# A transformer block with attention and an expert, on eight cores: merged input transfers and an earlier own h1

## The diff under test

Norm1's weights are fetched in one transfer with x's second pair of tiles. The first half of Q's weights comes with the first half of K's, the first half of V's with the second half of K's, and the second half of Q's with the second half of V's. So seven transfers behind the second pair of x become three, and each user waits for the whole of the transfer that holds its part. TensorE issues 9 dummy matmuls ahead of the modulation where there were 11. VectorE makes the own tile's h1 before it norms tiles 2 and 3. ScalarE makes the first part of K's high weights between the two halves of `h1hi`. TensorE does two of the four Q products ahead of the transposes of tiles 2 and 3.

```diff
@@ -31,7 +31,7 @@
 EPS = 1e-5
 Y_EARLY = 4
 
-WARM = {"inputs": 11, "modulation": 2, "h1": 1, "expert's norm": 2, "expert's row": 2}
+WARM = {"inputs": 9, "modulation": 2, "h1": 1, "expert's norm": 2, "expert's row": 2}
 
 
 R_COND, R_NORM, R_FB1, R_EB1 = 0, 1, 7, 15
@@ -78,8 +78,8 @@
     return slice(2 * k * P, 2 * (k + 1) * P)
 
 
-BLOCKS = {"x0": COLS + 2 * D, "x1": 2 * D, "nw1": 2 * D, "wq0": HALF, "wk0": HALF, "wv0": HALF, "wq1": HALF, "wk1": HALF,
-          "wv1": HALF, "context": CTX + 2 * INNER, "cross": INNER + 4 * D, "outs": 2 * PAIRS * D, "fw1": 2 * DFF, "ffn": 3 * DFF}
+BLOCKS = {"x0": COLS + 2 * D, "x1": 4 * D, "wqk": 2 * HALF, "wvk": 2 * HALF, "wqv": 2 * HALF,
+          "context": CTX + 2 * INNER, "cross": INNER + 4 * D, "outs": 2 * PAIRS * D, "fw1": 2 * DFF, "ffn": 3 * DFF}
 
 
 def block_program(nc, a, out):
@@ -97,11 +97,12 @@
 
 
         ident, half, warm = sb("ident", P, P), sb("half", P, QT), sb("warm", P, 7)
-        early, x1, nw1 = sb("early", P, COLS + 2 * D), sb("x1", P, 2 * D), sb("nw1", P, 2 * D)
+        early, x1 = sb("early", P, COLS + 2 * D), sb("x1", P, 4 * D)
+        nw1 = x1[:, 2 * D:4 * D]
         cols = early[:, 0:COLS]
         x = [early[:, COLS:COLS + D], early[:, COLS + D:COLS + 2 * D], x1[:, 0:D], x1[:, D:2 * D]]
-        wq, wk = sb("wq", P, 2, HALF), sb("wk", P, 2, HALF)
-        wv = sb("wv", P, 2, HALF)
+        wqk, wvk, wqv = sb("wqk", P, 2, HALF), sb("wvk", P, 2, HALF), sb("wqv", P, 2, HALF)
+        wq, wk, wv = [wqk[:, 0, :], wqv[:, 0, :]], [wqk[:, 1, :], wvk[:, 1, :]], [wvk[:, 0, :], wqv[:, 1, :]]
         context = sb("context", P, CTX + 2 * INNER)
         ctxT, wk2, wv2 = context[:, 0:CTX], context[:, CTX:CTX + INNER], context[:, CTX + INNER:CTX + 2 * INNER]
         cross = sb("cross", P, INNER + 4 * D)
@@ -181,8 +182,9 @@
 
 
         x_in = [sem("x_in0"), sem("x_in1")]
-        nw1_in, spread_in = sem("nw1_in"), sem("spread_in")
-        wq_in, wk_in, wv_in = [sem("wq_in0"), sem("wq_in1")], [sem("wk_in0"), sem("wk_in1")], [sem("wv_in0"), sem("wv_in1")]
+        spread_in = sem("spread_in")
+        wqk_in, wvk_in, wqv_in = sem("wqk_in"), sem("wvk_in"), sem("wqv_in")
+        wq_in, wk_in, wv_in = [wqk_in, wqv_in], [wqk_in, wvk_in], [wvk_in, wqv_in]
         context_in, cross_in, outs_in = sem("context_in"), sem("cross_in"), sem("outs_in")
         fw1_in, ffn_in, stored = sem("fw1_in"), sem("ffn_in"), sem("stored")
 
@@ -269,11 +271,9 @@
         def _(sp):
             sp.dma_start(early[:, :], piece("x0")).then_inc(x_in[0], 16)
             sp.dma_start(x1[:, :], piece("x1")).then_inc(x_in[1], 16)
-            sp.dma_start(nw1[:, :], piece("nw1")).then_inc(nw1_in, 16)
-            for j in range(2):
-                sp.dma_start(wq[:, j], piece(f"wq{j}")).then_inc(wq_in[j], 16)
-                sp.dma_start(wk[:, j], piece(f"wk{j}")).then_inc(wk_in[j], 16)
-                sp.dma_start(wv[:, j], piece(f"wv{j}")).then_inc(wv_in[j], 16)
+            sp.dma_start(wqk[:, :, :].rearrange("p w c -> p (w c)"), piece("wqk")).then_inc(wqk_in, 16)
+            sp.dma_start(wvk[:, :, :].rearrange("p w c -> p (w c)"), piece("wvk")).then_inc(wvk_in, 16)
+            sp.dma_start(wqv[:, :, :].rearrange("p w c -> p (w c)"), piece("wqv")).then_inc(wqv_in, 16)
             sp.dma_start(context[:, :], piece("context")).then_inc(context_in, 16)
             sp.dma_start(cross[:, :], piece("cross")).then_inc(cross_in, 16)
             sp.dma_start(spread[:, :, :].rearrange("p v d -> p (v d)"), a["spread"].to_broadcast([P, 6 * D])).then_inc(spread_in, 16)
@@ -300,12 +300,12 @@
                                         ALU.pow).then_inc(rstd_done, 1)
 
             def low_part(lo, w, hi, lo_done, j, columns):
-                nc.gpsimd.tensor_tensor(lo[:, j, columns], w[:, j, columns], hi[:, j, columns].bitcast(F32), ALU.subtract).then_inc(lo_done, 1)
+                nc.gpsimd.tensor_tensor(lo[:, j, columns], w[j][:, columns], hi[:, j, columns].bitcast(F32), ALU.subtract).then_inc(lo_done, 1)
 
             def split_weights(landed, count, hi, lo, w, hi_done, lo_done, j):
 
                 pool.wait_ge(landed, 16)
-                nc.gpsimd.tensor_copy(hi[:, j, :], w[:, j, :]).then_inc(hi_done, 1)
+                nc.gpsimd.tensor_copy(hi[:, j, :], w[j]).then_inc(hi_done, 1)
                 pool.wait_ge(hi_done, count)
                 low_part(lo, w, hi, lo_done, j, slice(0, HALF))
 
@@ -417,9 +417,8 @@
                 act.wait_ge(turned, k + 1)
                 nc.scalar.activation(h1hi[:, two_tiles(k)], h1_ps[k][:, 0:2 * P], ACT.Identity, bias=mod[:, 0, 1:2],
                                      scale=mod[:, 0, 0:1]).then_inc(h1_hi, 1)
-            act.wait_ge(wk_in[0], 16)
-            for k in range(2):
-                nc.scalar.copy(wkhi[:, 0, two_tiles(k)], wk[:, 0, two_tiles(k)]).then_inc(wk_act, 1)
+                act.wait_ge(wk_in[0], 16)
+                nc.scalar.copy(wkhi[:, 0, two_tiles(k)], wk[0][:, two_tiles(k)]).then_inc(wk_act, 1)
             high_unit(("Q", 0))
             high_unit(("K", 0))
             high_unit(("K", 1))
@@ -596,12 +595,14 @@
                 dve.wait_ge(x_in[k], 16)
                 statistics(N_X + 2 * k, x[2 * k:2 * k + 2], 2)
                 add_eps(N_X + 2 * k, 2, 1.0 + EPS, EPS * EPS)
-            for t in range(QT):
-                apply_norm(t // 2, N_X + t, n[:, t, :], x[t])
-
+            for t in (0, 1):
+                apply_norm(0, N_X + t, n[:, t, :], x[t])
             dve.wait_ge(own_turned, 1)
             dve.wait_ge(mod0_set, 2)
             modulate(h1T[:, 0:P], own_ps[:, 0:P], 0, h1_done)
+            for t in (2, 3):
+                apply_norm(1, N_X + t, n[:, t, :], x[t])
+
             dve.wait_ge(h1_hi, 1)
             modulate(h1T[:, P:2 * P], h1_ps[0][:, P:2 * P], 0, h1_done)
             low_h1(0)
@@ -775,7 +776,7 @@
                 pe.wait_ge(wq_in[i], 16)
                 pe.wait_ge(h1_done, 1)
                 w = slice(c * P, (c + 1) * P)
-                return mm(unit_bank["Q", i][:, w], wq[:, i, w], h1T[:, 0:P], start=True, stop=True)
+                return mm(unit_bank["Q", i][:, w], wq[i][:, w], h1T[:, 0:P], start=True, stop=True)
 
             def context_times(w, ps, first, count):
 
@@ -907,15 +908,19 @@
 
             keep_clock(s_ps[1], WARM["inputs"])
             pe.wait_ge(x_in[0], 16)
-            pe.wait_ge(nw1_in, 16)
+            pe.wait_ge(x_in[1], 16)
             modulation(0).then_inc(mod_ps, 1)
             keep_clock(s_ps[1], WARM["modulation"])
             pe.wait_ge(ident_done, 1)
             turn(n[:, 0, :], own_ps[:, 0:P], 1).then_inc(own_turned, 1)
             turn_rows(0).then_inc(turned, 1)
             keep_clock(s_ps[1], WARM["h1"])
+            for c in range(2):
+                queries(0, c)
             turn_rows(1).then_inc(turned, 1)
-            do_unit(("Q", 0))
+            for c in range(2, 4):
+                last = queries(0, c)
+            last.then_inc(unit_done, 1)
 
             for i in (0, 1, 2):
                 keys_part(i, 0)
@@ -1066,8 +1071,9 @@
     wq, wk, wv = (get(t + v).reshape(P, 2, HALF) for v in ("attn1_wq", "attn1_wk", "attn1_wv"))
     x = tiles[order].transpose(1, 0, 2)
     blocks = {
-        "x0": np.concatenate([vectors.T, x[:, 0:2].reshape(P, 2 * D)], axis=1), "x1": x[:, 2:4], "nw1": get(t + "norm1_w"),
-        "wq0": wq[:, 0], "wk0": wk[:, 0], "wv0": wv[:, 0], "wq1": wq[:, 1], "wk1": wk[:, 1], "wv1": wv[:, 1],
+        "x0": np.concatenate([vectors.T, x[:, 0:2].reshape(P, 2 * D)], axis=1), "x1": np.concatenate([x[:, 2:4].reshape(P, 2 * D), get(t + "norm1_w")], axis=1),
+        "wqk": np.concatenate([wq[:, 0], wk[:, 0]], axis=1), "wvk": np.concatenate([wv[:, 0], wk[:, 1]], axis=1),
+        "wqv": np.concatenate([wq[:, 1], wv[:, 1]], axis=1),
         "context": np.concatenate([get("ctx_1024")[batch].T, get(t + "attn2_wk"), get(t + "attn2_wv")], axis=1),
         "cross": np.concatenate([rows(get(t + "attn2_wq").T), get(t + "norm2_w"), get(t + "norm3_w")], axis=1),
         "outs": np.stack([rows(get(t + v)).reshape(P, PAIRS, D) for v in ("attn1_wo", "attn2_wo")], axis=1),
```

## The computation

```python
h1 = adaln(x, t, norm1_w, norm1_b)          # x: [512, 128] per batch, already layer-normed once
x = mha(h1, h1, wq, wk, wv, wo, bo) + x     # 16 heads of 64; wq, wk, wv: [128, 1024]
h2 = adaln(x, t, norm2_w, norm2_b)
x = mha(h2, context, ...) + x               # 32 context rows
h3 = adaln(x, t, norm3_w, norm3_b)
x = glu_ff(h3, ...) + x
# then a dense expert with relu and a last layer norm
def adaln(x, t, w, b):
    scale, shift = split(t @ w + b)
    return layernorm(x) * (1 + scale) + shift
```

## Where the time went without the edit

| what | us |
|---|---|
| median of 3 runs (lowest, highest) | 69.23 (68.06, 73.72) |
| profiled execution: its own time | 68.0 |
| profiled execution: span of the slowest core (all cores) | 66.2 (65.5 to 66.2) |
| TensorE busy in the span | 60.6 (91%) |
| VectorE busy | 46.1 (70%) |
| ScalarE busy | 40.9 (62%) |
| GpSimd busy | 16.4 (25%) |

### Profiler output for the unedited kernel

How to read it: one execution, slowest core, us unless ns; L and a number is a source line. 1 busy time by engine, 2 the same in 40 slices (tenths; PEclk the granted TensorE clock), 3 DMA queues, 4 the chain that set the end, 5 groups by cost and what they waited for, 6 DMA issues and landing times.

```text
span 66.2 us, 1515 instructions; the slowest of 8 cores (65.5 to 66.2 us)
## 1 busy us (share of the span) xinstructions
PE 60.6 (91%) x559; PEld 47.0 (71%) x560; DVE 46.1 (70%) x119; ACT 40.9 (62%) x88; POOL 16.4 (25%) x35
## 2 busy tenths in 40 slices
PE   5999999999999999999999999999998986999800
PEld 2337867677687788887787889887977774979600
DVE  0097595999899697996489746237589766469660
ACT  5301666549878992979559949406955877794010
POOL 4065079999973100100020020000003000003000
PEclk9999999999999999999999999999999999999999
DMA  0989979999999998100000000000000000000001
GB/s 0 215 171 231 226 228 383 317 314 254 135 181 309 349 353 270 50 4 10 5 0 0 10 0 0 0 0 10 0 0 0 0 0 0 0 0 0 0 0 40
DMA packets 2310, 6.73 MB, mean 102 GB/s; under 512 B 256, under 2 KB 768, under 8 KB 2048
## 3 DMA queue, kind: packets, MB, share of 16 engines
q1 hardware_dynamic: 2304, 6.65, 37.7%
HBM read 6.58 MB, written 0.07 MB: 100 GB/s over the span
## 4 chain that ended last, share of the span: by engine, by line
PE 87%; DVE 6%; ACT 2%; issue 1%; DVEq 0%; ACTq 0%
PE s_ps L833 10%; PE s_ps L742 10%; PE t_ps L886 9%; PE o_ps L771 6%; PE t_ps L806 3%; PE t_ps L860 3%; PE o_ps L860 3%; PE s_ps L897 3%; PE s_ps L886 3%; PE t_ps L771 3%; PE t_ps L809 2%; PE t_ps L807 2%; PE o_ps L1011 2%; PE s_ps L995 2%; PE t_ps L778 2%; PE o_ps L778 2%
## 5 line engine op out<-in xcount | busy, mean ns | idle before, releaser
L393 ACT ACTIVATE prob<-s_ps,negmax 128x512 f32<-128x512 f32 x16 | 11.0, 695 | 1.7 <-DVE negmax L568 1.7
L568 DVE TENSOR_REDUCE negmax<-s_ps 128x1 f32<-128x512 f32 x16 | 10.1, 679 | 0.8 <-PE s_ps L833 0.8
L742 PE MATMUL s_ps<-const-bfloat16-1.0 128*128 128x512 bf16 x17 | 6.9, 546 | 0.8 <-PEq L1089 0.8
L886 PE MATMUL t_ps<-PT,V 128*64 128x128 f32 x96 | 5.9, 276 | 0.0
L350 POOL COPY rsum<-inverse 128x256 f32<-128x256 f32 x4 | 1.6, 398 | 17.1 <-DVE inverse L574 17.1
L886 PEld LDWEIGHTS t_ps<-PT,V 128*64 128x64 f32 x96 | 5.2, 137 | 0.9 <-issue 0.9
L400 ACT COPY PT<-t_ps 128x1024 f32<-128x1024 f32 x3 | 3.0, 1015 | 3.5 <-PE t_ps L860 3.5
L412 ACT ACTIVATE mod<-o_ps,plus_one 128x1 f32<-128x1 f32 x2 | 0.5, 261 | 7.1 <-PE o_ps L747 7.1
L548 DVE TENSOR_TENSOR Klo<-o_ps,Khi 128x512 fp32r<-128x512 f32 x6 | 4.1, 688 | 0.8 <-ACT Khi L384 0.7
L742 PEld LDWEIGHTS s_ps<-const-bfloat16-1.0 128*128 128x128 bf16 x18 | 2.4, 140 | 3.2 <-issue 3.2
L554 DVE COPY V<-t_ps 128x512 f32<-128x512 f32 x6 | 4.0, 688 | 0.2
(11 more groups left out here) (211 smaller groups left out, 155.3 us busy)
## 6 DMA issues: line engine op xcount, KB each, us to landing
context<-in_all SPq DMA_DIRECT2D x1, 1040.0 KB, 10.2
outs<-in_all SPq DMA_DIRECT2D x1, 1024.0 KB, 19.2
cross<-in_all SPq DMA_DIRECT2D x1, 768.0 KB, 12.1
ffn<-in_all SPq DMA_DIRECT2D x1, 768.0 KB, 20.7
wq<-in_all SPq DMA_DIRECT2D x2, 256.0 KB, 5.4
wk<-in_all SPq DMA_DIRECT2D x2, 256.0 KB, 5.8
wv<-in_all SPq DMA_DIRECT2D x2, 256.0 KB, 6.4
fw<-in_all SPq DMA_DIRECT2D x1, 512.0 KB, 19.6
```

The lines of the kernel that those rows point to most:

```text
L393: nc.scalar.activation(prob[:, head % 8, :], s_ps[bank], ACT.Exp, bias=negmax[:, head:head + 1], accum_out=psumr[:, head:head + 1]).then_i ...
L568: nc.vector.tensor_reduce(negmax[:, head:head + 1], s_ps[2 * (p % 2) + h], AX_X, ALU.max, negate=True).then_inc(maxed, 1)
L742: mm(bank[:, :], ones[:, 0:P], ones, start=True, stop=True)
L886: last = mm(out_part(p)[h * DH:(h + 1) * DH, :], V[:, c, (2 * p + h) * DH:(2 * p + h + 1) * DH], PT[:, 2 * (p % 2) + h, c, :], start=(c == ...
```

## A guess before measuring

TensorE, 87% of the chain that ended last, was taken as the bound; the first key product at about 8.0 us for 8.58 takes 0.6 to 0.7 us off 68.06 us, likeliest 67.5 us, range 66.6 to 69.0 us.

## Timing with the edit

Slower: a run takes 2.1% more time than it did.

| what | before | after |
|---|---|---|
| median, us (lowest, highest; 7 runs each) | 68.56 (68.04, 73.72) | 69.66 (69.4, 70.41) |
| ratio of the times | 1 | 1.0212 (95% interval 1.0165 to 1.0258) |
| profiled execution, its own time | 68.0 | 70.41 |
| spans of the eight cores, us | 65.5 to 66.2 | 66.3 to 68.6 |
| TensorE busy on the slowest core, us | 60.6 | 61.1 |

The change made the kernel slower by about 2%. The ratios of times leave out executions in which a die ran at a lower clock throughout (in one experiment three of four), and also those over 1.5% above the fastest of the same kernel, which for the kernel before are executions with one late core.

A forecast was written before the change was run, and what follows sets the result against it.

The forecast's parts named there:

- Two dummies fewer free TensorE about 0.88 us earlier: Start of TensorE, ahead of the modulation: 9 dummies at about 0.44 us each end near 4.6 us; modulation forward 0.5 to 0.8 us.
- The merged transfer of x and Norm1's weights: Start-up loads: it starts where x's transfer did and lands at an estimated 4.3 to 4.9 us.
- Own h1: VectorE's norms of tiles 0 and 1 hold or slip by up to 0.5 us; own h1T starts at about 6.2 us, not 6.94.
- The transposes of tiles 2 and 3: These tiles are normed behind own h1, 0.61 us of VectorE; their transposes stay close to where they were or slightly earlier.
- the sum: Total of the start-up steps: first key product at about 8.0 us for 8.58, and 0.6 to 0.7 us off the end.
- The fewer, larger weight transfers should carry their bytes no later.: Loads of Q's, K's and V's weights: merging delays no bytes, and nobody waits for V at this point.
- K's low weights no longer hold up the second round of key products: GpSimd's low part: K's high weights are ready sooner, so it no longer sets the second round; no size given.
- Little of it should be lost behind: Chain behind K's first product: TensorE holds 87% of it, so a gain at the start should mostly reach the end.
- The strongest way to the other side: x's second pair lands late, norms held back, TensorE idle then slow: costs about 1.5 us, 69.6 us; slower by over 2%: 0.07.

## Review

### Why the prediction was wrong

The prediction was 67.5 us, a gain of about 1%; measured were 69.66 us, a loss of 2%.

**The cause.** The largest single cause, about half of the loss, is the removal of two dummy matmuls ahead of the modulation: more cores then start at a slow pace, and the slowest core sets the time. With that alone, the kernel before took 1.0145 of its time (1.0092 to 1.0198); with the two put back, the changed kernel fell from 1.0212 to 1.0102. The other half comes from the merged weights and the new order together: with six weight transfers and with TensorE and ScalarE in the old order, the changed kernel took 1.0106. Of this, the new order of all three engines costs 1.0051 (1.0022 to 1.0081) alone, and six weight transfers instead of three bring the changed kernel to 1.0127. Norm1's weights joined to x's second pair cost nothing that can be measured alone (1.0022, 0.9984 to 1.006). The single costs are not strictly additive, and that of the merged weights alone was not settled.

These ratios make the dummies look dearer alone than they are, because a core was late with eleven dummies too, in 13 of 48 executions of the kernel before (69.13 to 69.66 us), and all but one of these are left out. Means with them counted put the whole change at 1.6%, nine dummies alone at 0.9% and the new order alone at 0.8%; by these the two cannot be ranked.

**How two dummies fewer cost time.** A dummy takes 0.43 us at the start and 0.21 us at full pace. The rise to full pace came at a different moment on each core: before, the eleven took 4.15 to 4.85 us. Over the profiles of five kernels with eleven dummies, 24 of 40 cores rose before the last dummy, and of the other 16 one ran the modulation and the two dummies behind it at the slow pace (1.01 us for two dummies, not 0.59 us). Over five kernels with nine it was 12 of 40 that rose before the last dummy, and 10 of the other 28 that stayed slow. How long TensorE idled behind the dummies does not tell the slow cores from the others: in the kernel with nine dummies alone, idle times of 0.52 to 0.60 us left three cores slow, and 0.61 to 1.37 us did not on four. The Trainium skill says on the page TensorE: Matmul & The Clock Gate, section What's actually happening, that TensorE's clock has two levels set by how busy it has been, and that its monitor does not start with the kernel, so that the moment of the rise varies; the traces agree with both, by the spread above and by the two levels of duration. What decides it on a given core was not settled.

**The prediction's steps, one by one.**
- "Two dummies fewer free TensorE about 0.88 us earlier." True of the modulation, which began at 4.55 us at the earliest for 5.23 us before. This is the first step that failed: it priced the dummies by their own time and took the pace of what follows as given. Nine dummies alone cost 0.9% to 1.45%, where the step had a gain.
- The merged transfer of x and Norm1's weights was expected at 4.3 to 4.9 us and landed at 3.85 to 5.15 us by core. One value from one core stood for eight, and the slowest core sets the time.
- Own h1 was expected at about 6.2 us and began at 6.01 to 7.23 us: earlier than before on five cores, the slowest among them (6.01 us), and later on three.
- The transposes of tiles 2 and 3 were expected "close to where they were or a little earlier". For the working this is fair: own h1 at 6.2 us, 0.41 us for it and 0.60 us for the two norms give 7.2 us, and on the core that the prediction read they had been at 7.17 us. The second step that failed comes behind it: the sum moved the first key product forward by 0.58 us with own h1, although that product waits for the second half of `h1hi`, which is made of these transposes. With nothing late, own h1 to first key product took 2.20 to 2.26 us with the new order for 1.64 us before; from 6.2 us that gives about 8.4 us, not 8.0 us.
- "The fewer, larger weight transfers should carry their bytes no later." For K's half about right (7.06 to 8.05 us, then 7.03 to 8.42 us). For Q's half wrong, and this is the third step: it had landed at 5.98 to 7.28 us and now waited for K's. TensorE stood idle up to 2.04 us. The Trainium skill, on the page Perfetto Trace Analysis, section DMA Optimizations, has both sides: larger transfers use the bandwidth better, and splitting may let some of the work start sooner. Here the second counts: with six transfers of the same bytes, Q waited on one core only. The prediction did not look at the order on TensorE and ScalarE either, which puts the transposes and half of `h1hi` behind this wait: from Q to the first key product it took 1.68 us, and 0.91 to 1.00 us with the old order.
- K's low weights no longer hold up the second round of key products: right, but there was only 0.08 us to gain (9.15 to 9.46 us on the slowest core before, where such a step takes 0.23 us), and about as much was lost in front of the round with `h1lo`.
- The first key product, expected at about 8.0 us, began at 8.78 to 10.63 us.
- "Little of it should be lost behind" was right: span less start of that product stayed at 57.4 to 57.5 us on six of eight cores, and within 0.7 us of that where the clock had fallen.
- The strongest way to the other side named a late transfer, TensorE idle behind 9 dummies and slow products, at 69.6 us. The slow products came, on two of eight cores; the transfer's landing alone cost nothing measurable. That the time agrees with the measured 69.66 us is luck in good part: about half of the loss came from the wait for Q's and K's weights and from the new order, which this way does not name. The chance given to it was 0.07, and the range of 66.6 to 69.0 us did not reach it.

**Two costs that feed each other.** In six of the seven timed executions of the changed kernel, the slowest core had a mean granted clock of 0.975 or less. In the profile that core had risen to full pace and fell to half 0.3 us behind the wait for Q's and K's weights. Such a fall is seen on 12 of 56 cores with nine dummies and the merged weights. With eleven dummies and the same wait it was 2 of 80, both the slowest of their executions (70.37 and 70.57 us); with nine and six weight transfers 3 of 80; with nine dummies alone 1 of 32; and on none of the 384 cores of the kernel before. So short dummies and a long wait together cost more than a slow start. Why fewer cores fall with eleven was not tried.

### What to carry to other kernels

Dummy matmuls that raise the clock are not idle time to be reclaimed: count on how many cores the pace has risen when they end (here 24 of 40 with eleven, 12 of 40 with nine), and in how many executions a core is late. A transfer should be merged only with data needed no later than its own first reader, and a wait that may come late belongs behind work that is ready on the same engine. When a result is moved forward, follow the next product back to the input that comes last: here own h1 came earlier at the price of two norms on which the first key product hung. In a start-up phase, read all cores: the time is that of the worst, and a landing varies by a microsecond between them.

### What the runs showed of the hardware

TensorE's slow start is not in the granted clock of the stage rows: it stands at 1.00 (core 0 with nine dummies, 5.3 to 8 us) while a pair of dummies takes 1.01 us for 0.59 us. A fall from full pace is there (0.50 to 0.54 behind 2.04 us of idle time on core 5). Idle time alone decides neither the rise nor the fall. In the kernel with nine dummies alone, four cores with 0.61 to 1.37 us of idle time behind the dummies were at full pace right behind the modulation, and three with 0.52 to 0.60 us stayed slow until their Q products. In the changed kernel, one core fell behind 1.24 us without a matmul, and another kept full pace behind 1.29 us. What else decides it was not settled.
